# Gated cross-attention and feed-forward block: the gate's product from rounded parts, fewer repeats of a stand-in product, and new orders on all queues

## The chip, the cores and the metric

One core of a Trainium2 chip runs the whole kernel. The metric is the device time of one execution in microseconds (us); a median is taken over the runs. TensorE (PE) multiplies matrices, VectorE (DVE), ScalarE (ACT) and GpSimd (POOL) work element by element, and SyncE (SP) issues all transfers between memory and SBUF. PE writes its results to PSUM, which DVE and ACT can read.

## The reference

`x` is (4, 256, 256), the context is (4, 256, 64), there are 16 heads. In short:

```python
x = x + tanh(g0) * xattn(layernorm(x), ctx)      # rope, softmax over 256 keys, output projection
# then, with h = layernorm(x) (the last row of each batch makes the "thought"):
thought = layer_norm(h)[:, -1, :] @ agg_w + agg_b
for _ in range(4):
    t = gelu(layer_norm(thought) @ d1_w + d1_b)
    thought = thought + t @ d2_w + d2_b
broadcast = thought @ bc_w + bc_b
gate = sigmoid(h @ gate_w + gate_b)
x = x + tanh(g1) * layer_norm(h + gate * broadcast)
```

## The kernel before

The 1024 rows are cut into eight units `u` of 128 rows. The first four (`mixed`) hold 32 rows of each batch, the last four 128 rows of one batch. All work is cut into named steps: `("gq", U, j)` makes the folded queries of two units, `("smax", u, j)` the row maxima of the scores, `("st", u, g, lb)` the scores with keys as rows, `("pv", u, g)` probabilities times values, `("ctxT", u, half)`, `("out", u)` and `("out_rest", u)` the projection, `("y_stats", u)`, `("y_norm", u)`, `("yT", u)` and `("gate", u)` the gate of the feed-forward part, and `("f_y", u)`, `("f_pre", u)`, `("f_norm", u)` the end of a unit. The thought runs beside them: `c_stats`, `c_norm`, `thoughtT`, `agg`, then `up`, `down`, `downT` four times, `bc` and `bc_rows`. The first stage folds the weights (`wkcqT`, `qrT`, `qk`, `foldAT`, `foldA`, `woT`, `foldB`).

The order of the work is written out by hand: the table `SLOTS` gives every step a place on each of the five engines, and each engine goes through its own list in that order. A step that has nothing to do on an engine is skipped there. Nothing overtakes on an engine, so a step that waits holds back everything behind it. PSUM has four rings of two banks each (`max_ring`, `score_ring`, `ctx_ring`, `misc_ring`); a step of a ring starts when the step two before it has been read out.

A product that needs more than one rounding is made from parts: ACT copies the PSUM result to a rounded tile of type float32r (`..._hi`), DVE subtracts that from the PSUM result (`..._lo`), and PE takes three float32r products (`split_product`, L1180 to L1182). The gate's product is a plain float32 one (L1393): ACT copies the transposed `y` to `yT` (L917), and PE multiplies it by `gate_w` in two matmuls, which the trace shows as four.

`("keep", 0)` stands between `gate` 6 and `yT` 7 at the end of PE's list: `KEEP` = 12 products of 512 columns whose result nobody reads (L1379). SP's list holds the transfers: `q_hi_load` (u) copies a part of the queries inside SBUF once ACT has made it (L754), `load_x_rest` brings the last four units of `x` (L697), `load_g` two scalars (L711, L712), `load_small` six vectors (L714 to L719), `load_ffn` the three matrices `gate_w`, `agg_w` and `bc_w`. GpSimd turns the context (`kv_rope`, L804 to L809) batch by batch; `("kvT", i)` on PE needs two batches of it. POOL's list begins with a clearing of `q_hi` (L794).

Of the kernel before, what the change touches and what calls it, by code (L numbers as in the profile page):

```python
# [25 lines left out]
P = 128  # L26
# [20 lines left out]
KEEP = 12  # L47
# [59 lines left out]
        "up": (207, 238, 270, 295),
        "down": (223, 251, 279, 302),
        "downT": (225, 255, 283, 305),
        "bc": (319,),  # L110
        "bc_rows": (331, 332, 333),
        "f_y": (278, 306, 346, 348, 349, 389, 396, 418),
        "f_pre": (347, 357, 364, 384, 400, 402, 412, 420),
        "keep": (416,),
        "f_norm": (350, 380, 387, 393, 404, 413, 419, 422),
    },
    "dve": {
        "load_ident": (18,),
        "load_wkcq": (4, 10, 12, 20, 23, 28, 72, 116),
        "load_wqr": (8, 57, 73, 99),  # L120
        "load_wkr": (3,),
        "load_wq": (15, 24, 37, 58),
        "load_x": (19, 56),
        "load_x_rest": (234,),
        "load_rope": (17,),
        "load_ctx": (42,),
        "load_wo": (87, 128),
        "load_wkckv": (32,),
        "load_g": (80,),
        "load_small": (78,),  # L130
        "load_vec": (6,),
        "load_ffn": (249,),
        "wkrT": (29, 81),
        "kv_rope": (7,),
        "g_tanh": (169,),
        "kvT": (5, 36),
        "vecT": (93,),
        "wkcqT": (0, 2, 13, 16, 21, 33, 35, 39),
        "qrT": (11, 34, 40, 46),
        "qk": (1, 66, 71, 107),  # L140
        "foldAT": (9, 26, 52, 53),
        "foldA": (41, 43, 55, 61),
# [309 lines left out]
def gated_cross_attention_ffn(nc, t, out):  # L452
# [16 lines left out]
    with ExitStack() as ctx:  # L469
# [138 lines left out]
        def bank(e):  # L608
            return ps[:, place[e], :]
# [886 lines left out]
```

## Time and profile before

| what | value |
| --- | --- |
| median of 3 runs | 220.31 us (218.21 to 220.58) |
| the profiled execution's own time | 219.66 us |
| its span, first to last instruction | 217.9 us |
| busy share: PE, DVE, ACT, POOL | 92%, 79%, 48%, 36% |
| mean granted clock of PE | 0.981 |

The span is what the trace can show; 1.8 us of the execution's own time lie around it. Matmuls are pipelined: a matmul of 256 columns of type float32r is shown with 0.28 us, but the next one starts 0.12 us after it, so the step between starts is what it costs.

### The profile page before, as it was taken

What the parts mean: (1) busy time and instruction counts of PE and PEld (TensorE: products, weight loads), DVE (VectorE), ACT (ScalarE), POOL (GpSimd) and SP (SyncE); (2) the same over time, 40 slices, a digit from 0 to 9 for tenths busy, and PEclk for the clock granted to TensorE, in tenths of its full rate; (3) what the DMA queues carried; (4) which work ended last, traced back from release to release, by engine and by line L of the source; (5) the groups of instructions that cost most, each with busy time, mean ns of one, the idle gap of its engine ahead of it and who ended that gap; (6) DMA issues with size and microseconds to landing.
All of it is one profiled execution on the core that took longest, in us unless ns stands there. A gap on an engine that the chain in (4) does not pass through costs nothing.

```text
span 217.9 us, 6292 instructions
## 1 busy us (share of the span) xinstructions
PE 200.5 (92%) x2533; PEld 175.0 (80%) x2533; DVE 171.1 (79%) x407; ACT 104.0 (48%) x191; POOL 77.4 (36%) x161
## 2 busy tenths in 40 slices
PE   7699999889999998989999999999999999998950
PEld 5477988768789997878889878898987898897930
DVE  4166489989977799999697699686955798899785
ACT  2375676447458264336516565546544443615120
POOL 8960020023998529897300110000400204334072
PEclk9999999999999999999999999999999799999995
DMA  6999980719005846000000520001204000000001
GB/s 155 249 280 314 288 247 2 194 39 257 5 5 132 232 118 131 0 3 3 3 3 0 130 70 3 0 3 40 67 0 99 3 11 17 27 26 27 20 28 48
DMA packets 21716, 17.87 MB, mean 82 GB/s; under 512 B 5524, under 2 KB 19892, under 8 KB 21688
## 3 DMA queue, kind: packets, MB, share of 16 engines
q1 hardware_dynamic: 21688, 17.47, 31.4%
q8 instruction: 20, 0.33, 0.7%
q14 instruction: 8, 0.07, 0.1%
HBM read 12.16 MB, written 1.05 MB: 61 GB/s over the span
## 4 chain that ended last, share of the span: by engine, by line
PE 56%; DVE 25%; POOL 6%; issue 5%; DMA 3%; ACT 3%; POOLq 0%; SPq 0%; DVEq 0%; ACTq 0%
PE ps L1344 6%; PE ps L1331 5%; PE ps L1312 5%; PE ps L1333 5%; DVE row_max L1032 5%; PE ps L1180 4%; PE ps L1182 4%; PE ps L1181 4%; DVE q_split L1026 3%; DMA x<-in_x 3%; DVE q_split L1024 3%; PE ps L1393 3%; PE ps L1354 3%; PE ps L1436 2%; PE ps L1425 2%
## 5 line engine op out<-in xcount | busy, mean ns | idle before, releaser
L911 ACT ACTIVATE probs<-ps 128x512 f32<-128x512 f32 x64 | 36.5, 595 | 32.9 <-PE ps L1333 32.4
L817 POOL TENSOR_SCALAR var_eps<-mean_var 128x1 f32<-128x1 f32 (+1 forms) x29 | 7.3, 252 | 119.2 <-DVE mean_var L949 118.9
L1032 DVE TENSOR_REDUCE row_max<-ps 128x2 f32<-128x512 f32 x64 | 42.5, 681 | 2.7 <-PE ps L1312 2.3
L1344 PE MATMUL ps<-kv,probs 128*64 128x65 f32 x1024 | 34.9, 227 | 0.0
L1344 PEld LDWEIGHTS ps<-kv,probs 128*64 128x64 f32 x1024 | 32.4, 140 | 2.5 <-issue 1.7
L1331 PE MATMUL ps<-q_hi,kv_lo 128*128 128x512 f32 x64 | 27.7, 433 | 0.0
L1312 PE MATMUL ps<-kv_hi,q_split 128*128 128x256 f32 x128 | 26.0, 299 | 1.4 <-DVE q_split L1026 0.7
L1333 PE MATMUL ps<-q_split,kv_hi 128*128 128x512 f32 x64 | 25.5, 399 | 0.0
L1312 PEld LDWEIGHTS ps<-kv_hi,q_split 128*128 128x128 f32 x128 | 20.0, 189 | 4.3 <-issue 1.3
L1180 PE MATMUL ps<-xT_lo,A_hi 128*128 128x256 f32 x64 | 18.8, 293 | 0.9 <-DVE q_split L1026 0.7
L1180 PE MATMUL ps<-B_lo,ctxT_hi 128*128 128x256 f32 x64 | 18.6, 291 | 0.1
L818 POOL TENSOR_TENSOR rstd<-var_eps,minus_half 128x1 f32<-128x1 f32 (+1 forms) x29 | 17.5, 602 | 2.4
L914 ACT ACTIVATE ctxT_hi<-ps 128x512 fp32r<-128x512 f32 x16 | 9.6, 600 | 18.1 <-PE ps L1354 18.0
L1182 PE MATMUL ps<-xT_hi,A_lo 128*128 128x256 f32 x64 | 18.1, 282 | 0.0
L1182 PE MATMUL ps<-B_hi,ctxT_lo 128*128 128x256 f32 x64 | 18.1, 282 | 0.0
L1181 PE MATMUL ps<-xT_hi,A_hi 128*128 128x256 f32 x64 | 18.1, 282 | 0.0
L1181 PE MATMUL ps<-B_hi,ctxT_hi 128*128 128x256 f32 x64 | 18.1, 282 | 0.0
L897 ACT ACTIVATE q_split<-ps 64x512 fp32r<-64x512 f32 x16 | 9.4, 589 | 13.8 <-PE ps L1182 13.8
L1045 DVE TENSOR_TENSOR ctxn<-ps,prob_sum_inv 128x256 f32<-128x256 f32 x32 | 13.6, 425 | 1.1
L1180 PEld LDWEIGHTS ps<-xT_lo,A_hi 128*128 128x128 f32 x64 | 12.2, 190 | 1.9 <-DVE q_split L1026 1.5
L1049 DVE TENSOR_TENSOR ctxT_lo<-ps,ctxT_hi 128x512 fp32r<-128x512 f32 x16 | 11.0, 686 | 3.3 <-ACT ctxT_hi L914 3.2
L1331 PEld LDWEIGHTS ps<-q_hi,kv_lo 128*128 128x128 f32 x64 | 12.3, 193 | 1.2
(151 smaller groups left out, 436.8 us busy)
## 6 DMA issues: line engine op xcount, KB each, us to landing
q_hi<-q_split SPq DMA_DIRECT2D x16, 256.0 KB, 4.4
wq<-in_L_xattn_Wq SPq DMA_DIRECT2D x4, 512.0 KB, 8.6
wo<-in_L_xattn_Wo SPq DMA_DIRECT2D x2, 1024.0 KB, 10.9
w_rest<-in_L_ffn_d_w SPq DMA_DIRECT2D x2, 1024.0 KB, 5.7
wkcq<-in_L_xattn_w_kc_q SPq DMA_DIRECT2D x8, 192.0 KB, 4.6
out_x<-fin SPq DMA_DIRECT2D x8, 128.0 KB
wqr<-in_L_xattn_W_qr SPq DMA_DIRECT2D x4, 192.0 KB, 5.3
x<-in_x SPq DMA_DIRECT2D x8, 64.0 KB, 6.0
```

The lines of the kernel that those rows point to most:

```text
L818: pool.tensor_tensor(rstd[0:rows, n:n + 1], var_eps[0:rows, n:n + 1], minus_half[0:rows, :], ALU.pow).then_inc(rstd_made, 1)
L911: act.activation(probs[:, n % PROBS_BUFS, lb, :], bank(e), ACT.Exp).then_inc(free[place[e]], 1)
L1032: dve.reduce_max(row_max[:, s % 2, 2 * j:2 * j + 2], bank(e).rearrange("p (h l) -> p h l", h=2), AX.X).then_inc(free[place[e]], 1)
L1045: dve.tensor_tensor(dst, r[:, :, 0:DC], prob_sum_inv[:, :].unsqueeze(2).to_broadcast([P, HG, DC]), ALU.mult).then_inc(free[place[e]], 1)
L1049: dve.tensor_tensor(ctx_cols(ctxT_lo, e), ctx_from(e), ctx_cols(ctxT_hi, e).bitcast(F32), ALU.subtract).then_inc(free[place[e]], 1)
L1180: pe.matmul(dst, a_hi, b_lo, start=first, stop=False)
L1181: pe.matmul(dst, a_hi, b_hi, start=False, stop=False)
L1182: return pe.matmul(dst, a_lo, b_hi, start=False, stop=last)
L1312: ins = pe.matmul(bank(e)[:, i * S:(i + 1) * S], q_split[s // 2 % 2][:, c:c + P], kv_hi2[:, kv_batch(s, j // 2), :], start=True, stop=True)
L1331: pe.matmul(bank(e), kv_lo[:, b, ls], q_hi[:, u % 2, g * HG * P:(g + 1) * HG * P], start=True, stop=False)
L1333: pe.matmul(bank(e), kv_hi2[:, b, ls], q_split[U % 2][:, q], start=False, stop=True).then_inc(done, 1)
L1344: ins = pe.matmul(bank(e)[q:q + 64, hh * (DC + 1):(hh + 1) * (DC + 1)], probs[:, n % PROBS_BUFS, lb, hh * P + q:hh * P + q + 64], kv1[:, k ...
```

## The change

The gate's product is made by `split_product` as the others are. ACT rounds `gate_w` once (128x512) and each transposed `y` (128x256), DVE makes the rest of both. `KEEP` goes from 12 to 5. `bc_w` is loaded into the tile of `agg_w`, once `agg` has been taken, at SP's place of `down` 1. `row_pick` shrinks: the rows of the broadcast are picked by a column of the identity matrix, repeated. And all five lists of `SLOTS` have new orders. With steps left out that do nothing on an engine, their beginnings and ends are:

```
SP before: load_ctx load_ident load_rope load_wkcq:0.0 load_wqr:0 load_wkcq:0.1 ... load_wo:0 load_wq:2
           load_wq:3 load_x:1 load_wkckv load_wo:1 q_hi_load:0 load_x_rest shiftT:0 (d1_w) q_hi_load:1
           shiftT:1 load_g load_small q_hi_load:2 (d2_w) (last rows) shiftT:2 load_ffn q_hi_load:3 ...
SP after:  load_wkcq:0.0 load_rope load_ctx load_wqr:0 load_ident load_wkcq:0.1 ... load_x:1 load_wo:0
           load_wq:2 load_wq:3 load_wkckv load_wo:1 q_hi_load:0 load_g load_x_rest shiftT:0 (d1_w)
           load_small q_hi_load:1 shiftT:1 load_ffn q_hi_load:2 (d2_w) (last rows) shiftT:2 q_hi_load:3 ...
PE before: wkcqT:0.0 wkcqT:0.1 wkcqT:1.0 kvT:0 qrT:0 wkrT:0 wkrT:1 wkcqT:1.1 kvT:1 qk:0 wkcqT:2.0 qrT:1 ...
PE after:  wkcqT:0.0 kvT:0 wkcqT:0.1 wkcqT:1.0 wkrT:0 qrT:0 wkrT:1 wkcqT:1.1 wkcqT:2.0 kvT:1 qk:0 qrT:1 ...
DVE before, start of the queries:
           gq:0.0 qrT:3 woT:1 gq:0.1 x_stats:2 x_stats:3 x_norm:2 foldA:2 smax:0.0 smax:0.2 foldA:3 x_norm:3
DVE after: x_stats:2 woT:1 gq:0.0 x_stats:3 x_norm:2 gq:0.1 x_norm:3 foldA:2 smax:0.0 woT:3 foldA:3
DVE before, end:
           pv:7.2 pv:7.3 ctxT:7.1 f_pre:5 f_norm:4 out_rest:7 y_stats:7 f_y:6 gate:6 y_norm:7 f_pre:6
           f_norm:5 gate:7 f_y:7 f_pre:7 f_norm:6 f_norm:7
DVE after: pv:7.2 pv:7.3 yT:6 f_norm:4 ctxT:7.1 f_pre:5 f_y:6 out_rest:7 y_stats:7 gate:6 y_norm:7
           f_pre:6 yT:7 f_norm:5 gate:7 f_y:7 f_pre:7 f_norm:6 f_norm:7
```

PE's end is the same but for the number of repeats: `pv` 7.3, `yT` 6, `ctxT` 7.1, `out` 7, `out_rest` 7, `gate` 6, `keep`, `yT` 7, `gate` 7. On DVE `yT` 0 stands behind `y_stats` 1, ahead of `smax` 3.7. In code:

```diff
-KEEP = 12
+KEEP = 5
...
                 if name == "yT":
                     filled(act, e)
-                    act.activation(yT[:, :, :].rearrange("p k q -> p (k q)"), bank(e)[:, 0:KB * P], ACT.Copy
-                                   ).then_inc(free[place[e]], 1)
+                    if e[1] == 0:
+                        act.wait_ge(gate_w_in, 16)
+                        act.activation(gate_parts[:, :, 0, :], gate_w[:, :, :], ACT.Copy).then_inc(gate_hi_made, 1)
+                    act.activation(yT_hi[:, :, :].rearrange("p k q -> p (k q)"), bank(e)[:, 0:KB * P], ACT.Copy
+                                   ).then_inc(hi_done, 1)
...
+                if name == "yT":
+                    if e[1] == 0:
+                        dve.wait_ge(gate_w_in, 16)
+                        dve.wait_ge(gate_hi_made, 1)
+                        dve.tensor_tensor(gate_parts[:, :, 1, :], gate_w[:, :, :], gate_parts[:, :, 0, :].bitcast(F32),
+                                          ALU.subtract).then_inc(gate_lo_made, 1)
+                    dve.wait_ge(hi_done, split_n[e])
+                    dve.tensor_tensor(yT_lo[:, :, :].rearrange("p k q -> p (k q)"), bank(e)[:, 0:KB * P],
+                                      yT_hi[:, :, :].rearrange("p k q -> p (k q)").bitcast(F32), ALU.subtract
+                                      ).then_inc(free[place[e]], 1)
...
                 if name == "gate":
                     u = e[1]
-                    pe.wait_ge(gate_w_in, 16)
+                    if u == 0:
+                        pe.wait_ge(gate_lo_made, 1)
                     taken(pe, ("yT", u))
                     for kb in range(KB):
-                        ins = pe.matmul(bank(e)[:, 0:D], yT[:, kb, :], gate_w[:, kb, :], start=(kb == 0),
-                                        stop=(kb == KB - 1))
+                        ins = split_product(bank(e)[:, 0:D], yT_hi[:, kb, :], yT_lo[:, kb, :], gate_parts[:, kb, 0, :],
+                                            gate_parts[:, kb, 1, :], kb == 0, kb == KB - 1)
```

## Rows read from the trace of the kernel before

**Rows 1.** The page's chain that ended last, shares by engine.
```profile
PE 56%; DVE 25%; POOL 6%; issue 5%; DMA 3%; ACT 3%; POOLq 0%; SPq 0%; DVEq 0%; ACTq 0%
```
**Rows 2.** Busy time by stretch (length, then each engine's), and the granted clock.
```profile
12.60:32.00 19.40, 19.12 (x220) 15.89 (x221) 12.32 (x27) 12.60 (x25) 3.06 (x9) 1.00 1.09 296
32.00:60.00 28.00, 26.01 (x242) 21.94 (x241) 26.73 (x49) 15.28 (x27) 8.55 (x18) 1.00 0.38 99
60.00:97.00 37.00, 35.48 (x448) 32.29 (x446) 31.94 (x72) 17.23 (x34) 27.89 (x54) 1.00 0.38 91
97.00:178.00 81.00, 79.59 (x1183) 70.91 (x1184) 62.71 (x170) 41.83 (x72) 12.86 (x29) 0.98 0.12 29
178.00:202.00 24.00, 23.16 (x349) 20.43 (x348) 21.49 (x59) 10.10 (x22) 8.49 (x16) 1.00 0.08 25
```
**Rows 3.** PE's timeline at the opening: start, us, line, operation, idle before.
```profile
6.10 0.66 PE L1218 MATMUL ps<-consts,wkcq 128*96 128x128 f32 x4 [0.66 <-DMA wkcq<-in_L_xattn_w_kc_q]
...
9.48 0.65 PE L1197 MATMUL ps<-consts,kv 128*65 128x128 f32 x4 [0.62 <-POOL kv L809]
...
13.87 0.69 PE L1218 MATMUL ps<-consts,wkcq 128*96 128x128 f32 x4
14.48 1.09 PE L1229 MATMUL ps<-wkcqT,wqr 96*64 96x128 f32 x16
```
**Rows 4.** The chain that ended last, 30 to 60 us: start, us, what.
```profile
38.90 6.75 DMA x<-in_x
```
**Rows 5.** SP's timeline: the issues of q_hi's first part and load_g.
```profile
37.46 1.40 SPq L754 DMA_DIRECT2D q_hi<-q_split  x2
...
62.88 0.59 SPq L711 DMA_DIRECT2D g_raw<-in_g_xattn  x1
63.51 0.43 SPq L712 DMA_DIRECT2D g_raw<-in_g_ffn  x1
```
**Rows 6.** DVE's timeline around the load of x's rest.
```profile
45.67 0.43 DVE L948 BATCH_NORM_STATS2 bn<-x 128x6 f32<-128x256 f32 x1 [0.60 <-DMA x<-in_x]
```
**Rows 7.** Groups by line: products, then subtractions and copies, mean ns.
```profile
L1045 DVE TENSOR_TENSOR ctxn<-ps,prob_sum_inv 128x256 f32<-128x256 f32 x32 | 13.6, 425 | 1.1
L1049 DVE TENSOR_TENSOR ctxT_lo<-ps,ctxT_hi 128x512 fp32r<-128x512 f32 x16 | 11.0, 686 | 3.3 <-ACT ctxT_hi L914 3.2
```
**Rows 8.** PE's timeline, 187 to 218 us: split products, then the end.
```profile
193.66 0.28 PE L1181 MATMUL ps<-B_hi,ctxT_hi 128*128 128x256 f32 x1
193.78 0.28 PE L1182 MATMUL ps<-B_hi,ctxT_lo 128*128 128x256 f32 x1
...
196.84 1.02 PE L1393 MATMUL ps<-gate_w,yT 128*128 128x256 f32 x4
197.70 0.60 PE L1354 MATMUL ps<-consts,ctxn 128*128 128x128 f32 x4
...
205.62 3.14 PE L1379 MATMUL ps<-q_split,kv_hi 128*128 128x512 f32 x12
208.60 0.38 PE L1385 MATMUL ps<-consts,y 128*128 128x128 f32 x2
209.54 1.10 PE L1393 MATMUL ps<-gate_w,yT 128*128 128x256 f32 x4 [0.56 <-ACT yT L917]
```
**Rows 9.** DVE's timeline at the end.
```profile
202.68 0.69 DVE L1049 TENSOR_TENSOR ctxT_lo<-ps,ctxT_hi 128x512 fp32r<-128x512 f32 x1 [1.44 <-ACT ctxT_hi L914]
...
205.66 0.48 DVE L1057 SCALAR_TENSOR_TENSOR x<-ps,g_tanh,x 128x256 f32<-128x256 f32 x1
...
208.09 0.43 DVE L1158 SCALAR_TENSOR_TENSOR gt<-gt,bc_all 128x256 f32<-128x256 f32 x1 [0.30 <-ACT gt L923]
...
210.75 0.48 DVE L1083 SCALAR_TENSOR_TENSOR gt<-ps,rstd,gate_b 128x256 f32<-128x256 f32 x1 [0.19 <-PE ps L1393]
```
**Rows 10.** Busy time and granted clock where it fell.
```profile
168.00:169.00 1.00, 1.00 (x33) 1.00 (x30) 0.78 (x2) 0.04 (x1) 0.00 (x0) 0.74 0.73 227
169.00:171.70 2.70, 2.70 (x32) 2.39 (x30) 2.53 (x9) 0.00 (x0) 1.55 (x4) 0.50 0.03 6
```

More of the change, by code:

```diff
@@ L114 @@
-        "keep": (416,),
-        "f_norm": (350, 380, 387, 393, 404, 413, 419, 422),
+        "load_wkcq": (2, 5, 14, 16, 31, 32, 37, 101),
+        "load_wqr": (0, 22, 74, 282),
+        "load_wkr": (94,),
+        "load_wq": (4, 23, 87, 92),
+        "load_x": (25, 119),
+        "load_x_rest": (100,),
+        "load_rope": (3,),
+        "load_ctx": (6,),
+        "load_wo": (64, 109),
+        "load_wkckv": (180,),
+        "load_g": (13,),
+        "load_small": (24,),
+        "load_vec": (76,),
@@ L116 @@
+        "keep": (413,),
+        "f_norm": (350, 352, 386, 390, 417, 419, 420, 422),
     },
     "dve": {
[L118 to L142, printed above, removed]
-        "woT": (47, 48, 64, 68, 70, 85, 94, 96),
-        "foldB": (82, 98, 106, 108),
-        "x_stats": (14, 25, 50, 51, 100, 102, 167, 180),
@@ new lines @@
+        "load_wo": (2, 60),
+        "load_wkckv": (31,),
+        "load_g": (13,),
+        "load_small": (3,),
+        "load_vec": (68,),
+        "load_ffn": (306,),
+        "wkrT": (17, 72),
+        "kv_rope": (0,),
+        "g_tanh": (30,),
+        "kvT": (40, 43),
+        "vecT": (95,),
+        "wkcqT": (7, 18, 20, 28, 34, 46, 50, 51),
+        "qrT": (22, 37, 53, 56),
+        "qk": (6, 97, 103, 156),
+        "foldAT": (27, 36, 41, 85),
+        "foldA": (49, 57, 67, 74),
+        "woT": (47, 61, 69, 73, 89, 90, 94, 100),
@@ new lines @@
+        "load_wo": (18, 96),
+        "load_wkckv": (53,),
+        "load_g": (13,),
+        "load_small": (48,),
+        "load_vec": (109,),
+        "load_ffn": (343,),
+        "wkrT": (22, 27),
+        "kv_rope": (1,),
+        "g_tanh": (121,),
+        "kvT": (24, 36),
+        "vecT": (19,),
+        "wkcqT": (0, 9, 21, 31, 34, 38, 44, 72),
+        "qrT": (26, 39, 49, 54),
+        "qk": (37, 41, 58, 63),
+        "foldAT": (40, 52, 66, 67),
+        "foldA": (43, 56, 70, 73),
+        "woT": (59, 68, 71, 74, 85, 92, 98, 209),
@@ new lines @@
+        "load_wo": (119, 211),
+        "load_wkckv": (23,),
+        "load_g": (4,),
+        "load_small": (11,),
+        "load_vec": (57,),
+        "load_ffn": (290,),
+        "wkrT": (24, 71),
+        "kv_rope": (6,),
+        "g_tanh": (10,),
+        "kvT": (3, 42),
+        "vecT": (200,),
+        "wkcqT": (8, 15, 18, 22, 27, 80, 86, 157),
+        "qrT": (17, 55, 81, 221),
+        "qk": (16, 61, 94, 239),
+        "foldAT": (56, 76, 108, 115),
+        "foldA": (36, 40, 46, 175),
@@ new lines @@
+        "load_wo": (70, 78),
+        "load_wkckv": (77,),
+        "load_g": (81,),
+        "load_small": (100,),
+        "load_vec": (44,),
+        "load_ffn": (134,),
+        "wkrT": (48, 63),
+        "kv_rope": (7,),
+        "g_tanh": (173,),
+        "kvT": (24, 54),
+        "vecT": (99,),
+        "wkcqT": (9, 17, 20, 22, 52, 66, 104, 153),
+        "qrT": (4, 16, 32, 36),
+        "qk": (6, 43, 67, 119),
+        "foldAT": (19, 23, 82, 88),
+        "foldA": (15, 18, 46, 86),
+        "woT": (26, 39, 101, 105, 107, 114, 280, 312),
@@ L380 @@
+        "f_y": (227, 254, 263, 313, 320, 389, 391, 413),
+        "f_pre": (255, 305, 307, 326, 373, 402, 408, 419),
+        "keep": (302,),
+        "f_norm": (380, 383, 386, 397, 409, 416, 417, 422),
     },
```

491 lines of the change are left out of this document (219 added, 272 removed), and 60 rows, old and new, of the table SLOTS.

## The prediction

> **What bounds the kernel now.** I read four views, in this order. The page's chain is PE's for 56% and DVE's for 25% [rows 1]: PE is the first limit, DVE the second, and no stall is large. The busy time by stretch says where each of them rules [rows 2]. From 12.6 to 32 us PE idles for 0.3 of 19.4 us while DVE idles for 7.1: PE alone sets the pace. From 32 to 60 DVE works 26.7 of 28 us and PE has 2.0 us of idle time: DVE sets it. After that PE is 96 to 98% busy; its idle time from 60 to 202 us is 37.0 - 35.5 + 81.0 - 79.6 + 24.0 - 23.2 = 3.8 us in all, and that is all that a better order can win there unless work goes away. DVE is close behind: 31.9 of 37 us up to 97, and 21.5 of 24 in the stretch from 178. Third, the timeline of the opening: PE transposes the first weights at 6.10 us and begins kvT 0 at 9.48, having waited for GpSimd's turned context [rows 3]. Fourth, the chain between 30 and 60 us: its longest piece by far is a transfer, x's last 512 KB, 6.75 us from 38.90 [rows 4], and DVE sat idle for it for 0.60 us [rows 6].
>
> **The opening: kvT 0 moves ahead of wkcqT 0.1 and 1.0.** Before, these two were done while PE would have waited for GpSimd anyway. In the new order PE does wkcqT 0.0, which ends at 6.76, and then stands before kvT 0 until about 9.45; GpSimd's list is unchanged up to there, so nothing brings the context sooner. Some 2.7 us of PE's time pass empty, where before there was work in them. Four such transposes take 14.48 - 13.87 = 0.61 us of PE [rows 3], so two steps put 1.2 us behind the wait. PE has 0.3 us of idle time up to 32 us to give back. By my walk through the new list, step after step with these durations, qk 0 and wkcqT 2.0 are both done at 15.6 instead of 14.5. I take +1.1 us, from 0.8 to 1.5. The other side of it: DVE had time to spare, and its new list does x_stats 2 before gq 0.0 (0.6 us, a statistic of 0.43 [rows 6] and its aggregate) and leaves less between foldA 2 and the queries. By the same walk gq 0.3 comes 0.8 us late instead of 1.1. So **+0.8 us** at 38 us.
>
> **load_g moves ahead of x's rest.** q_hi_load 0 waits for ACT's part of gq 0.3 and holds SP until 37.46; its two issues take 1.40 us, then x's rest is issued at 38.90. Now load_g's two issues stand between, 0.59 and 0.43 us [rows 5], with 0.04 between them. DVE needs that x at x_stats 4, and it already waited 0.60 us for it [rows 6]. The wait grows by what is put in front: **+1.05 us**, in the stretch where DVE has no slack. Below: 0.3, if the transfer shortens when it starts apart from q_hi's; above: 1.5, if the 256 tiny pieces of load_g cost time on the DMA engines too. Contrary to the change's name I see nothing of x's rest loaded earlier; what moves ahead is load_x 1, for which nobody waits in the trace of before. load_small now precedes q_hi_load 1, some 3.7 us of issues, but st 1.0.0 needs that only after 65 us, and the copy would have been issued at 47.6: hidden, with over 8 us to spare.
>
> **The gate on PE.** A gate was two float32 matmuls, shown as four, from 196.84 to 197.70: 0.86 us. Split products start 0.12 us apart (193.66, 193.78), six of them take 0.72 us [rows 8]. That saves 0.14 us for each of eight gates: 1.1 us. Seven stand where PE sets the pace or nearly so: **-0.8 us**, between -0.3 and -1.1.
>
> **The gate on DVE and ACT.** Each gate adds a subtraction of 128x256, 0.42 us by the row of that size, and once one of 128x512, 0.69 us by its row [rows 7]: 8 x 0.42 + 0.69 = 4.1 us on DVE. The source of the second is in SBUF, for which I have no row; I take it as the same. Of the 4.1 us, 1.5 (gate_w's rest, yT 0 and 1) fall between 97 and 108 us, 0.4 at 130, and five times 0.42 after 178. DVE has 18.3 us of idle time from 97 to 178, but it is in order, and PE's slack is 1.4 us there. Bounds: nothing, if it all fits into DVE's gaps; 3.7 us, if DVE rules throughout. The row it is nearest to is the one from 97 to 178, where DVE is 77% busy: I take **+0.9 us** (a fifth of what falls before 178, half of what falls in the stretch at 178 where DVE is 90% busy, less what waits anyway). ACT's 0.6 us for gate_w lies in front of DVE's share, and ACT is half idle.
>
> **The end.** DVE waited 1.44 us before 202.68 for ctxT 7.1 [rows 9]; the new list puts yT 6 and f_norm 4 there (0.42 + 0.98), which fits. After it stand f_pre 5 and f_y 6, and out_rest 7 begins at about 205.2 instead of 205.66 [rows 9]. y_norm 7 is then done near 207.05. Before, twelve repeats from 205.62 kept PE until 208.6, 0.23 us each, and y 7 had to wait for them [rows 8]; five end at 206.9 and hold up nobody. But the gate now needs DVE as well: yT 7's subtraction stands behind f_pre 6, which begins at 208.09 [rows 9] less the 0.7 that it gains, and takes 1.56. So y's rest is made at 209.4, the product ends 0.14 us sooner after its operands, and gate 7 on DVE begins at 210.5 instead of 210.75 [rows 9]: **-0.25 us** of the 1.6 that the repeats give up. The gain at this place is eaten by a wait for DVE behind f_pre 6. Bounds: -0.9 (DVE takes yT 7 at once) and +0.4.
>
> Everything else (bc_w at down 1, about 35 us before bc; the smaller row_pick, the same ten matmuls) costs nothing while that cover lasts.
>
> **Sum.** 0.8 + 1.05 - 0.8 + 0.9 - 0.25 = +1.7 us, against the profiled execution's 219.66 us. The new orders of the middle move many steps by one to three places with the same work. I can't walk all of them, and they can win up to the 3.8 us of PE's idle time; I take 0.4 for them. That gives 219.66 + 1.3 = **221.0 us**. The profiled execution lies 0.65 us below the median of the three runs (220.31), so this is 0.3% above that median. A measurement of this kernel can tell about 1% from no change, that is below 218.1 or above 222.5.
>
> **Rivals.**
>
> *The orders win (faster).* The middle's idle time of PE is recovered to three quarters (-2.9 us), the gate saves its full 1.1 us, and DVE's additions fit into its 18.3 us of gaps. The opening still costs 0.8 and x's rest is late by 0.3: 219.66 - 2.9 - 1.1 - 0.25 + 1.1 = 216.5, say 216.8. For it: PE has hardly a wait that a name could be put to, and small waits are what orders mend. Against: DVE is as busy, and it gets more work.
>
> *The loss at the opening is given back.* From 32 us DVE rules, and if its own list is the true limit, PE's 1.1 us vanish in PE's 2.0 us of idle time there; only x's rest counts: 219.66 + 0.5 - 0.8 + 0.9 - 0.25 - 0.5 = 219.5.
>
> *The clock falls in the new gap (slower).* PE's clock is at 2.4 GHz from the first transposes on. It fell to 1.2 GHz once in the middle: 0.74 of full between 168 and 169, 0.50 up to 171.7, while PE was shown as wholly busy [rows 10], right after the ten products of bc_rows, which use 4 of 128 rows. Now PE stands empty for 2.7 us at the opening, with one step of transposes ahead of it. If the clock falls there and stays low as long as it did in the middle, 3.4 us pass at half rate, of which 1.7 are lost: 222.7. It decides if PE's products between the warming ones and 9.5 us no longer hold the clock. With five repeats in place of twelve the last gate is open to the same thing, for 0.7 us more. The Trainium skill, TensorE: Matmul & The Clock Gate, Part 1, calls the throttled state the default and says that activity releases it, so that idle gaps bring it back; by that rule the new gap and the shorter `keep` both speak against this change. The trace agrees only half: its one fall came with PE busy.
>
> *DVE becomes the bound (slower).* If DVE's 3.7 us before the last unit count in full while PE's saving is worth nothing: 219.66 + 1.85 + 3.7 - 0.25 - 1.0 = 224.0. It decides where DVE is already near 90% busy (60 to 97 us: 86%; from 178: 90%), and would not at 77% [rows 2].
>
> **How the numbers follow.** The forecast has 36%, the winning orders 24%, the loss given back 17%, the clock 13%, DVE as the bound 10%. From these: below 218.1 lie the winning orders and a bit of the third case, 0.27; above 222.5 most of the clock's case, DVE's, and the upper end of the forecast's own (219 to 223), 0.29; between them 0.44. The range reaches from 216.5 to 223.8; it leaves about one in ten out on each side.
>
> **What would show it.** In the trace after: PE idle from about 6.8 to 9.4 us; x_stats 4 on DVE with a wait of 1.3 us or more for x in place of 0.60, beginning near 47.5 us; six products of 0.12 us to a gate; DVE's busy time 4 us higher; at the end yT 7's rest right behind f_pre 6, with PE waiting for it; the clock at 1.0 in the opening. I am wrong if GpSimd's context is there earlier than 9.4, if x's rest lands no later, or if PE's idle time from 60 to 202 us shrinks by more than 1 us.

## The result, and the profile after

The kernel after takes **222.01 us** (median of 4 runs, 221.06 to 222.85), against 220.0 us for the kernel before in the same comparison. The ratio is **1.0124** (95% interval 1.0083 to 1.0165): slower by 1.24%, some 2.7 us, and between 1.8 and 3.6 us by its interval. The two medians lie 2.0 us (0.9%) apart, inside the same interval; the text goes by the ratios. The forecast was 221.0 us and a change within 1%; the range held the time. By the ratio the case that came is the one with a chance of 0.29, slower by over 1%, though the interval reaches below 1% and 222.01 lies under the 222.5 us that the prediction had set for that case. Each ratio in this text leaves out the runs that lie more than 1.5% above the fastest of their own kernel, which are 7 of 12 of a_both_back, 4 of 12 of a_fp32_kvT_warm7, one of 12 each of a_kvT_back, a_fp32_gate and a_fp32_kvT_back, and none of the others.

The page of the kernel after, its chain by engine and the busy time by stretch (columns as in [rows 2]). The traced execution has a span of 223.2 us, 2 to 4 us over the spans of the four timed runs (219.3 to 221.1), and its clock is low in three stretches of 3.41 us (at 9.7, 156.4 and 173.5 us) where that of [rows 10] is low in one; what is peculiar to this execution is set apart below.

```profile
PE 203.0 (91%) x2542; PEld 176.0 (79%) x2542; DVE 172.5 (77%) x416; ACT 104.3 (47%) x192; POOL 77.7 (35%) x161
PE 47%; DVE 30%; issue 6%; ACT 5%; POOL 5%; DMA 4%; SPq 1%; POOLq 0%; DVEq 0%
```
```profile
12.60:32.00 19.40, 18.81 (x233) 15.85 (x232) 10.61 (x24) 13.17 (x27) 2.41 (x7) 0.99 1.09 288
32.00:60.00 28.00, 25.46 (x218) 21.11 (x215) 26.12 (x46) 16.66 (x30) 7.48 (x16) 1.00 0.48 117
60.00:97.00 37.00, 36.31 (x466) 31.75 (x467) 31.14 (x72) 16.58 (x31) 26.08 (x51) 1.00 0.27 73
97.00:178.00 81.00, 78.60 (x1171) 69.98 (x1171) 61.71 (x171) 39.87 (x69) 16.61 (x35) 0.96 0.13 32
178.00:202.00 24.00, 23.95 (x313) 21.29 (x311) 22.30 (x58) 10.70 (x22) 5.54 (x10) 1.00 0.08 22
```

Against [rows 1, 2]: PE's share of the chain fell from 56 to 47% and DVE's rose from 25 to 30%. PE's idle time from 60 to 202 us is 0.69 + 2.40 + 0.05 = 3.1 us in place of 3.8. These windows don't hold the same work in both; between the same two row maxima, the 25th and the 52nd, it is 2.0 us in place of 2.9, so the new orders did close gaps, in spite of DVE's new work. In the opening DVE does 10.6 us of work up to 32 us where it did 12.3: everything there comes later.

**PE's opening** (timeline; columns as in [rows 3]), and the granted clock around it:

```profile
1.44 4.63 PE L1204 MATMUL ps<-B_hi 128*128 128x256 f32 x10 [1.44 <-DVE B_hi L975]
7.08 0.69 PE L1236 MATMUL ps<-consts,wkcq 128*96 128x128 f32 x4 [1.01 <-DMA consts<-in_consts]
9.48 0.99 PE L1215 MATMUL ps<-consts,kv 128*65 128x128 f32 x4 [1.72 <-POOL kv L814]
10.27 1.92 PE L1236 MATMUL ps<-consts,wkcq 128*96 128x128 f32 x8
```
```profile
9.00:10.00 1.00, 0.52 (x3) 0.52 (x4) 0.00 (x0) 0.00 (x0) 0.90 (x3) 0.83 1.18 181
10.00:13.00 3.00, 3.00 (x17) 2.42 (x15) 1.30 (x3) 0.59 (x1) 2.39 (x8) 0.50 1.11 268
13.00:14.00 1.00, 1.00 (x17) 0.85 (x16) 0.00 (x0) 0.93 (x2) 0.80 (x2) 0.97 1.10 346
```

The order did what was read from it: kvT 0 begins at 9.48 as before, behind a wait of 1.72 us for GpSimd, with wkcqT 0.1 and 1.0 behind it. Two things were not in the sum (the second was one of its rivals). The first transposes begin at 7.08 and not at 6.10, having waited 1.01 us for the identity matrix, which SP now loads behind four other steps. And the granted clock is 0.50, the lower level of 1.2 GHz, from 9.65 to 13.06 us: the eight transposes at 10.27 are shown with 1.92 us, where four took 0.69 at the full clock.

A third thing was not in the sum either. What PE waits for up to 36 us, behind kvT 0 (waits view: total, times, longest):

```profile
PE ps L1281 <- ACT AT L884: 0.6, 2, 0.3
PE ps L1271 <- ACT qk L881: 0.3, 1, 0.3
PE ps L1330 <- DVE q_split L1034: 0.2, 1, 0.2
```

That is 1.03 us between kvT 0 and the first row maximum. The kernel before has no such wait there, and all ten traces with the new orders have these four.

**x's last part:** the chain's row, SP's issues, and the statistic on DVE that waits for it ([rows 4 to 6] before).

```profile
44.11 4.74 DMA x<-in_x
```
```profile
40.31 1.39 SPq L759 DMA_DIRECT2D q_hi<-q_split  x2
41.75 1.10 SPq L713 DMA_DIRECT2D g_raw<-in_g_xattn  x1
42.89 1.17 SPq L714 DMA_DIRECT2D g_raw<-in_g_ffn  x1
44.11 1.16 SPq L699 DMA_DIRECT2D x<-in_x  x1
```
```profile
48.87 0.43 DVE L956 BATCH_NORM_STATS2 bn<-x 128x6 f32<-128x256 f32 x1 [1.19 <-DMA x<-in_x]
```

load_g's two issues took 1.10 and 1.17 us on SP behind q_hi's, where they took 0.59 and 0.43 in [rows 5], so x's rest is issued 2.4 us after q_hi's end. But it then lands in 4.74 us, not 6.75. DVE waits 1.19 us where it waited 0.60.

**The gate and the end:** the new groups on DVE, then PE's last gate product, then DVE ([rows 7 to 9] before).

```profile
L1089 DVE TENSOR_TENSOR yT_lo<-ps,yT_hi 128x256 fp32r<-128x256 f32 x8 | 3.3, 413 | 0.0
L1086 DVE TENSOR_TENSOR gate_parts<-gate_w,gate_parts 128x512 fp32r<-128x512 f32 x1 | 0.8, 790 | 0.0
```
```profile
211.44 1.31 PE L1397 MATMUL ps<-q_split,kv_hi 128*128 128x512 f32 x5
212.88 0.41 PE L1403 MATMUL ps<-consts,y 128*128 128x128 f32 x2
215.06 0.35 PE L1198 MATMUL ps<-gate_parts,yT_hi 128*128 128x256 f32 x1 [1.76 <-DVE yT_lo L1089]
```
```profile
208.45 0.69 DVE L1057 TENSOR_TENSOR ctxT_lo<-ps,ctxT_hi 128x512 fp32r<-128x512 f32 x1 [0.18 <-ACT ctxT_hi L919]
...
213.04 0.42 DVE L1176 SCALAR_TENSOR_TENSOR gt<-gt,bc_all 128x256 f32<-128x256 f32 x1 [0.30 <-ACT gt L931]
...
214.52 0.39 DVE L1089 TENSOR_TENSOR yT_lo<-ps,yT_hi 128x256 fp32r<-128x256 f32 x1
...
216.11 0.48 DVE L1101 SCALAR_TENSOR_TENSOR gt<-ps,rstd,gate_b 128x256 f32<-128x256 f32 x1 [0.29 <-PE ps L1200]
```

yT 7's rest stands behind f_pre 6 (213.04 to 214.52), and PE waits 1.76 us for it. From ctxT 7.1's rest to the last gate on DVE it is 216.11 - 208.45 = 7.66 us; in [rows 9] it was 210.75 - 202.68 = 8.07.

**Where the 2.7 us lie.** DVE takes 64 row maxima in both kernels, so they are marks that can be laid side by side. The table is worked out from the starts of the 1st, 25th, 52nd and 64th of them in each trace (us); "low" is a stretch with the clock at 0.50.

| trace | to 1st | 1st-25th | 25th-52nd | 52nd-64th | 64th-end | low ahead of 15 us |
| --- | --- | --- | --- | --- | --- | --- |
| before | 32.48 | 43.2 | 76.2 | 27.9 | 38.1 | none |
| b_x_ahead | 32.79 | 42.5 | 76.2 | 27.9 | 38.1 | none |
| b_kvT_ahead | 34.81 | 42.5 | 76.2 | 27.9 | 38.1 | 9.0-12.4 |
| b_gate_split | 32.36 | 43.1 | 78.2 | 27.8 | 40.1 | none |
| after | 35.42 | 43.7 | 76.4 | 30.1 | 37.6 | 9.7-13.1 |
| a_g_back | 35.77 | 43.1 | 76.4 | 27.4 | 37.6 | up to 13.8 |
| a_kvT_back | 33.67 | 43.3 | 76.4 | 27.4 | 37.6 | none |
| a_both_back | 34.84 | 43.1 | 76.5 | 26.0 | 37.6 | 8.2-11.6 |
| a_ident_kvT_back | 34.51 | 43.1 | 76.5 | 27.6 | 38.1 | 10.0-13.4 |
| a_fp32_gate | 35.84 | 43.2 | 75.4 | 27.6 | 36.9 | 10.1-13.5 |
| a_fp32_kvT_back | 34.21 | 43.2 | 75.4 | 27.5 | 36.9 | none |
| a_fp32_kvT_warm7 | 34.63 | 43.2 | 75.4 | 26.2 | 36.9 | none |
| a_fill | 35.61 | 43.8 | 76.4 | 27.5 | 38.3 | 7.9-11.3 |
| a_fill_warm7 | 34.52 | 43.1 | 76.5 | 28.3 | 37.6 | none |

The 30.1 of the kernel after holds two things. PE waits there for the copy of `shift`, which landed 3.48 us after its issue at 152.66 and 1.85 us after it in a_kvT_back; then the clock is low from 156.42 to 159.84, in a stretch that no other trace has:

```profile
156.28 0.63 PE L1349 MATMUL ps<-q_hi,kv_lo 128*128 128x512 f32 x1 [1.02 <-DMA q_hi<-shift]
```

a_fill_warm7 has the same wait with 0.78 us and no second low stretch (28.3). With the 27.4 of a_kvT_back in its place, the loss is 2.9 in the opening, 0.5 and 0.2 after it, less 0.5 and 0.5: 2.6 us. Nearly all of it is made before the first query is scored.

### The profile page after: what moved, and what is told of

Same layout as the page of the kernel before. It is cut to its first block, busy times and chain, and to the rows that moved or that the text cites. A ratio compares the mean times of both kernels' runs of the same rounds, so it can differ in the third digit from the quotient of the medians.

```text
span 223.2 us, 6321 instructions
## 1 busy us (share of the span) xinstructions
PE 203.0 (91%) x2542; PEld 176.0 (79%) x2542; DVE 172.5 (77%) x416; ACT 104.3 (47%) x192; POOL 77.7 (35%) x161
## 3 DMA queue, kind: packets, MB, share of 16 engines
HBM read 12.15 MB, written 1.05 MB: 59 GB/s over the span
## 4 chain that ended last, share of the span: by engine, by line
PE 47%; DVE 30%; issue 6%; ACT 5%; POOL 5%; DMA 4%; SPq 1%; POOLq 0%; DVEq 0%
PE ps L1362 7%; PE ps L1198 5%; PE ps L1330 5%; PE ps L1200 5%; PE ps L1199 5%; DVE row_max L1040 4%; PE ps L1349 4%; PE ps L1351 4%; DVE bn L956 3%; DVE ctxn L1053 3%; DVE q_split L1034 2%; DVE q_split L1032 2%; DMA x<-in_x 2%; PE ps L1372 2%; PE ps L1454 2%
## 5 line engine op out<-in xcount | busy, mean ns | idle before, releaser
L1362 PE MATMUL ps<-kv,probs 128*64 128x65 f32 x1024 | 35.7, 228 | 0.0
L1362 PEld LDWEIGHTS ps<-kv,probs 128*64 128x64 f32 x1024 | 33.0, 142 | 3.6 <-issue 2.7
L1349 PE MATMUL ps<-q_hi,kv_lo 128*128 128x512 f32 x64 | 27.5, 430 | 1.1 <-DMA q_hi<-shift 1.0
L1330 PE MATMUL ps<-kv_hi,q_split 128*128 128x256 f32 x128 | 26.9, 305 | 1.4 <-DVE row_max L1040 0.8
L1349 PEld LDWEIGHTS ps<-q_hi,kv_lo 128*128 128x128 f32 x64 | 12.4, 194 | 2.8 <-issue 1.3
```

The lines of the kernel that those rows point to most:

```text
L1330: ins = pe.matmul(bank(e)[:, i * S:(i + 1) * S], q_split[s // 2 % 2][:, c:c + P], kv_hi2[:, kv_batch(s, j // 2), :], start=True, stop=True)
L1349: pe.matmul(bank(e), kv_lo[:, b, ls], q_hi[:, u % 2, g * HG * P:(g + 1) * HG * P], start=True, stop=False)
L1362: ins = pe.matmul(bank(e)[q:q + 64, hh * (DC + 1):(hh + 1) * (DC + 1)], probs[:, n % PROBS_BUFS, lb, hh * P + q:hh * P + q + 64], kv1[:, k ...
```

## The experiments

Each ratio is that of the runs to the kernel before in the same comparison, with its 95% interval. In the names a_ is the kernel after with an edit, b_ the kernel before. Orders are edited by a small addition to the function that makes the plan, which takes a step out of an engine's list and puts it ahead of another:

```diff
+MOVES = (("pe", ("kvT", 0), ("wkrT", 0)),)
...
-    return [entry for _, entry in sorted(at)]
+    plan = [entry for _, entry in sorted(at)]
+    for eng, step, ahead_of in MOVES:
+        if eng == engine:
+            plan.remove(step)
+            plan.insert(plan.index(ahead_of), step)
+    return plan
```

**a_kvT_back: kvT 0 back behind wkcqT 0.1 and 1.0** (the tuple above, on the kernel after).

> The changed kernel with kvT 0 put back behind the first three weight transposes on PE, all else as changed (its own ratio is 1.0124, about 2.7 us). If the opening is what costs, with the clock that falls in its gap in the changed kernel's trace (9.7 to 13.1 us), this wins back 0.8 to 2.5 us: ratio 1.001 to 1.009, the first row maximum on DVE near 32.5 us instead of 35.4, and the clock at 1.0 through the opening. If VectorE's added work is the cost, the ratio stays at 1.011 to 1.014, with the first row maximum earlier all the same. If the opening's loss is absorbed where VectorE rules, the lead is gone by 50 us.

Measured: 1.0031 (0.9994 to 1.0069). PE's opening in its trace:

```profile
6.65 2.06 PE L1246 MATMUL ps<-consts,wkcq 128*96 128x128 f32 x12 [1.02 <-DMA consts<-in_consts]
9.48 0.65 PE L1225 MATMUL ps<-consts,kv 128*65 128x128 f32 x4 [0.77 <-POOL kv L824]
```

All twelve transposes are done while GpSimd turns the context, the clock stays at full, and the first row maximum comes 1.75 us sooner. One step moved by two places is worth 0.0093, or 2.0 us, of the 2.7; by the intervals of the two ratios it is 0.004 to 0.015. The first row maximum came at 33.67 and not near the expected 32.5, so the opening has a loss besides this step's.

**b_kvT_ahead: the same move on the kernel before**, `("pe", ("kvT", 0), ("wkcqT", 0, 1))`.

> The kernel before with kvT 0 moved ahead of wkcqT 0.1 on PE, nothing else. If the step alone costs what it won back in the changed kernel (0.9%), the ratio is 1.005 to 1.010; the two transposes behind the wait are 1.2 us (0.5%), the rest would be a clock that falls in some executions. If it needs the late identity or the other new orders to hurt, 0.998 to 1.003.

Measured: 1.0093 (1.0056 to 1.0131), the same size from the other side.

```profile
6.12 0.66 PE L1228 MATMUL ps<-consts,wkcq 128*96 128x128 f32 x4 [0.23 <-DMA wkcq<-in_L_xattn_w_kc_q]
9.47 1.12 PE L1207 MATMUL ps<-consts,kv 128*65 128x128 f32 x4 [2.69 <-POOL kv L819]
```
```profile
9.00:12.00 3.00, 2.53 (x12) 2.33 (x12) 0.52 (x1) 0.00 (x0) 2.76 (x8) 0.50 1.15 219
```

Here the gap is the 2.7 us of the prediction, and the clock falls before it ends (low from 8.99 to 12.40). No other part of the change is in this kernel: the move alone does it. The first row maximum comes 2.33 us later than before and the 25th 1.65 later: 0.7 us is won back in between, where DVE no longer waits for x (x's rest landed 5.11 us after its issue in this trace, 6.75 before).

**a_g_back: load_g back ahead of load_small**, `("sp", ("load_g",), ("load_small",))`.

> The changed kernel with load_g put back behind x's rest. If load_g in front of x's rest costs its two issues (they took 1.10 and 1.17 us there, not 0.59 and 0.43), VectorE's wait at x_stats 4 falls from 1.19 us to about 0.1 and the ratio to 1.005 to 1.008. If the rival holds, that VectorE catches up behind it anyway, the wait falls and the ratio stays within 0.2% of 1.0124.

Measured: 1.0117 (1.0076 to 1.0158), 0.0007 less than the kernel after. SP and DVE in its trace:

```profile
42.12 1.10 SPq L709 DMA_DIRECT2D x<-in_x  x1
```
```profile
48.54 0.43 DVE L966 BATCH_NORM_STATS2 bn<-x 128x6 f32<-128x256 f32 x1 [0.49 <-DMA x<-in_x]
```

x's rest is issued right behind q_hi's, and DVE's wait falls from 1.19 to 0.49, not to the 0.1 that was expected. In the trace that gives back 0.5 us up to the 25th row maximum; in the time it can't be told from nothing. Its clock was low from the start to 13.8 us, so its opening is no evidence.

**b_x_ahead: x's rest ahead of q_hi_load 0 in the kernel before**, `("sp", ("load_x_rest",), ("q_hi_load", 0))`.

> The kernel before with x's rest issued ahead of q_hi_load 0, so 10 us earlier. The wait of 0.60 us at x_stats 4 goes for good; by the prediction's account of that stretch this is worth up to 0.6 us, ratio 0.997 to 1.000. If VectorE catches up behind that wait anyway, as load_g's case suggests (1.0117 against 1.0124), 1.000; if the transfer then holds back q_hi's, whose copy st 0.0.0 waits for, up to 1.005.

Measured: 1.0001 (0.9976 to 1.0025).

```profile
45.29 0.42 DVE L958 BATCH_NORM_STATS2 bn<-x 128x6 f32<-128x256 f32 x1
```

The wait of [rows 6] is gone altogether, and the time is the same; the interval leaves room for a gain of 0.5 us. The trace doesn't show the 0.60 us made up for further on: from the 1st to the 25th row maximum it takes 42.5 us and not 43.2, and the later columns are those of before. Its first row maximum came 0.3 us later, with PE waiting 0.36 us for a piece of wkcq. So the wait for x looks like a part of the bound in the traces, and its worth, 0.5 us or less, is too small for the ratio.

**a_both_back: both steps back.**

> Both steps put back. If the two orders are the cause of the whole loss, the ratio is 0.994 to 1.002; if the gate's parts on VectorE or the other new orders cost as well, it stays at 1.004 or above. If the two losses cover each other, it is no lower than the lower of the single ones.

Measured: 0.9998 (0.9953 to 1.0043), from five of its twelve runs; the median of all twelve is 221.05 us, 0.8% above the kernel before, with spans from 215.5 to 222.5. In its trace the clock is low from 8.2 to 11.6 us, behind a wait for the identity matrix until 7.5 us. It is inconclusive: the spread is wider than what it should tell apart.

**a_ident_kvT_back: kvT 0 back, and SP loads the identity matrix ahead of the turning tables**, `("sp", ("load_ident",), ("load_rope",))`.

> The changed kernel with kvT 0 put back on PE and the identity matrix issued second on SP instead of fifth. The changed kernel and the two with kvT 0 back waited for the identity (consts) until 6.65 to 7.54 us, and the clock fell to 0.5 at 8.2 us in one of them; the kernel before begins at 6.10. If the late identity is the second half of the opening's loss, PE begins near 6.1, no execution has the clock low before 13 us, the runs lose their upper cluster (221.5 to 221.9) and the ratio is 0.995 to 1.001. If it doesn't matter, the ratio stays at 1.003 with the same two clusters.

Measured: 1.0083 (1.0053 to 1.0112), worse than kvT 0 back alone (1.0031) and outside both of the expected values.

```profile
5.86 0.96 PE L1247 MATMUL ps<-consts,wkcq 128*96 128x128 f32 x4
7.71 1.42 PE L1247 MATMUL ps<-consts,wkcq 128*96 128x128 f32 x8 [0.89 <-DMA wkcq<-in_L_xattn_w_kc_q]
```

The first transposes came 0.8 us sooner and gave nothing, because the next pieces of wkcq landed only by 7.71; the clock was low from 10.0 to 13.4. The identity matrix was not what the opening lacked. Why it became worse stays open; its low stretch is one candidate.

**b_gate_split: the kernel before's orders with the new gate.** The kernel after's code with the `SLOTS` of before, the eight DVE steps of yT put by hand to where their operand is ready, and `KEEP` at 12.

```diff
-KEEP = 5
+KEEP = 12
...
+MOVES = (("dve", ("yT", 0), ("up", 0)), ("dve", ("yT", 1), ("smax", 4, 3)), ("dve", ("yT", 2), ("ctxT", 3, 0)),
+         ("dve", ("yT", 3), ("ctxT", 6, 0)), ("dve", ("yT", 4), ("ctxT", 6, 1)), ("dve", ("yT", 5), ("f_pre", 4)),
+         ("dve", ("yT", 6), ("ctxT", 7, 1)), ("dve", ("yT", 7), ("f_norm", 5)))
```

> The new gate alone: the changed code with the orders of before, VectorE's part of yT placed by hand, 12 repeats. By the prediction's terms -0.8 us on PE, +0.9 us on VectorE, and at the end about +1 us (yT 7's rest waits behind f_pre 6 and the repeats still hold PE): ratio 1.000 to 1.006. If VectorE's 4.1 us count in full, 1.010 to 1.015; if only PE's saving counts, 0.995.

Measured: 1.0252 (1.021 to 1.0295), 5.5 us slower than before and above even the 1.010 to 1.015 that was expected for DVE's 4.1 us counting in full. The traced execution is a quick one of this kernel (221.6 us, where its timed runs have spans from 221.6 to 223.7), only 3.7 us over that of before. The table has 2.0 us of it from the 25th to the 52nd row maximum, where four of the nine subtractions lie, and 2.0 in the tail with the other five. At the end PE waits again for yT 7's rest behind f_pre 6:

```profile
213.38 0.36 PE L1215 MATMUL ps<-gate_parts,yT_hi 128*128 128x256 f32 x1 [1.26 <-DVE yT_lo L1106]
```

So the new gate costs more in the old lists than in the new ones (below): 2.0 + 2.0 us against 1.0 + 0.7 by the marks, 5.5 against 1.8 by the ratios. The places of DVE's eight steps were picked by hand, and no other placing was run.

**a_fp32_gate: the new orders with the old gate**, yT copied by ACT alone, the gate two float32 products, `KEEP` at 5.

```diff
-SPLIT = ("kvT", "xT", "foldA", "foldB", "gq", "ctxT", "yT")
+SPLIT = ("kvT", "xT", "foldA", "foldB", "gq", "ctxT")
...
-                        ins = split_product(bank(e)[:, 0:D], yT_hi[:, kb, :], yT_lo[:, kb, :], gate_parts[:, kb, 0, :],
-                                            gate_parts[:, kb, 1, :], kb == 0, kb == KB - 1)
+                        ins = pe.matmul(bank(e)[:, 0:D], yT[:, kb, :], gate_w[:, kb, :], start=(kb == 0),
+                                        stop=(kb == KB - 1))
```

> The changed kernel with the gate's plain float32 product in its orders, so without VectorE's 4.1 us and with 1.1 us more on PE. If VectorE's part is a cost here as it was with the orders of before (1.0252), the ratio falls from 1.0124 to 1.000 to 1.007, and PE's wait of 1.76 us for yT 7's rest at the end goes. If the new orders have hidden it, the ratio stays at 1.010 to 1.014.

Measured: 1.0040 (1.0018 to 1.0062), so the gate costs 0.0084, or 1.8 us, in the new orders (0.004 to 0.013 by the two intervals). The table has it in the two stretches that hold gates: 76.4 - 75.4 = 1.0 and 37.6 - 36.9 = 0.7. PE's idle time in them is 1.1 instead of 2.0 us and 8.7 instead of 9.8, so the loss is time in which PE stands still. It also shows what the orders win by themselves against the kernel before: 76.2 - 75.4 = 0.8 and 38.1 - 36.9 = 1.2 us.

**a_fill: stand-in products in the gap ahead of kvT 0.** Before its wait for the turned context PE multiplies zeros, with the order of the steps untouched.

```diff
+FILL = 4
...
                 if name == "kvT":
+                    for _ in range(FILL if e[1] == 0 else 0):
+                        pe.matmul(bank(e)[:, 0:D], B_hi[:, 0, 0:P].bitcast(F32), B_hi[:, 1, :].bitcast(F32),
+                                  start=True, stop=True)
                     pe.wait_ge(kv_made, 2 * e[1] + 2)
```

> The kernel after, with four stand-in products of zeros (float32, 128x256, as the warming ones) on PE between its first transposes and its wait for the turned context, so that the gap of 1.7 to 2.7 us ahead of kvT 0 is filled with work that gives nothing. Theory 1 (the empty stretch lets the clock fall a little later, and that is most of what the opening lost): the granted clock stays at 1.0 from its first rise on, the first row maximum on DVE comes near 33.8 us in place of 35.4, and the ratio falls from 1.012 to about 1.005. Theory 2 (the order of the steps itself costs, whatever PE does in the gap): the first row maximum stays at or above 35 us and the ratio at 1.010 to 1.014; the products could even delay kvT 0 by up to 0.3 us. Theory 3 (the fall is counted from what comes after the gap, the transposes, not from the gap): a low stretch is there in spite of the products.

Measured: 1.0131 (1.0082 to 1.018). The timeline, then the clock:

```profile
7.33 0.69 PE L1240 MATMUL ps<-consts,wkcq 128*96 128x128 f32 x4 [1.97 <-DMA consts<-in_consts]
7.85 3.56 PE L1214 MATMUL ps<-B_hi 128*128 128x256 f32 x8
11.21 0.66 PE L1219 MATMUL ps<-consts,kv 128*65 128x128 f32 x4
```
```profile
7.00:8.00 1.00, 0.67 (x5) 0.67 (x6) 0.00 (x0) 0.00 (x0) 0.84 (x4) 0.95 1.19 265
8.00:11.00 3.00, 3.00 (x9) 2.35 (x8) 0.00 (x0) 0.59 (x1) 2.76 (x8) 0.50 1.17 204
```

The low stretch is there in spite of the products, but it doesn't speak for theory 3 either, as it began at 7.9 us, with the products and ahead of the transposes behind them, and it stayed with PE busy without a break. In this trace the clock had first risen at 4.49. In all six traces whose clock rose and fell again in the opening, it fell 3.41 us after its first rise, with PE empty for 1.4 to 2.6 us between the two (1.97 here). The four products took twice as long (3.4 us, where 1.7 is an estimate from the pace of those in a_fill_warm7) and pushed kvT 0 to 11.21. What stood in front was the other empty stretch, 1.97 us before 7.33, for the identity matrix.

**a_fill_warm7: both empty stretches filled**, seven warming products in place of five and three more ahead of kvT 0.

```diff
-WARM = 5
+WARM = 7
+FILL = 3
```

> The kernel after, its order of steps untouched, with both empty stretches of PE's opening filled by stand-in products of zeros: seven warming products in place of five (up to the identity matrix) and three more ahead of the wait for kvT 0. Theory 1 (PE's empty stretches let the clock fall, and about 1.7 us of the opening's loss are that; in the run with only the second stretch filled the clock fell right after the first one): no granted clock under 1.0 ahead of 15 us, kvT 0 at 9.4 to 9.8 us, the first row maximum on DVE near 33.8 us (35.4 in the kernel after), ratio 1.003 to 1.007. Theory 2 (the clock falls in the opening whatever PE does, and the order is what costs): a low stretch is there, or the first row maximum is at 35 us without one, ratio 1.010 to 1.014.

Measured: 1.0127 (1.0096 to 1.0157). The timeline and the clock:

```profile
1.44 5.76 PE L1205 MATMUL ps<-B_hi 128*128 128x256 f32 x14 [1.44 <-DVE B_hi L976]
7.08 0.68 PE L1240 MATMUL ps<-consts,wkcq 128*96 128x128 f32 x4
7.60 1.46 PE L1214 MATMUL ps<-B_hi 128*128 128x256 f32 x6
9.50 0.65 PE L1219 MATMUL ps<-consts,kv 128*65 128x128 f32 x4 [0.44 <-POOL kv L815]
```
```profile
9.00:15.00 6.00, 5.56 (x62) 4.70 (x63) 2.64 (x6) 3.85 (x8) 4.11 (x11) 1.00 1.12 277
```

On the clock theory 1 holds in this trace: the empty stretches are down to 0.44 us and there is no low stretch; the first row maximum is at 34.52, 0.9 us sooner than 35.42, though later than the 33.8 of theory 1. On the time theory 2 holds: the ratio is that of the kernel after. The two intervals leave room for a gain of up to 1.1 us, so the 0.9 us of the trace are neither shown nor excluded in the time. Nothing that was run shows in the time that keeping the clock up in the opening wins anything.

**a_fp32_kvT_back: old gate and kvT 0 back, the other orders new. a_fp32_kvT_warm7: the same with `WARM = 7`.**

> The kernel after with two of its parts undone: the gate's product in plain fp32 again (no rounded parts, nothing of it on DVE or ACT but the copy of yT), and kvT 0 on PE back behind wkcqT 0.1 and 1.0. Theory 1 (the two losses are separate and add up: 0.84% for the gate, 0.93% for kvT 0): ratio 0.995, between 0.992 and 0.998, so somewhat faster than the kernel before, which would mean that the new orders alone are worth about 1 us. Theory 2 (the orders were made for the new gate, and without it the two gains overlap): ratio 1.000 to 1.003.

> As the one before it (fp32 gate, kvT 0 back), with seven warming products in place of five, so that PE has no empty time between them and its first transposes, which wait for the identity matrix until 6.6 to 7.5 us. Theory 1 (PE's empty time of about 1 us in front of the first transposes is what lets the clock fall in some executions): no low stretch ahead of 15 us, the same ratio as the one before or up to 0.5% less, and a narrower spread of the runs. Theory 2 (that wait is harmless): the same ratio, or 0.1 to 0.3% more where the identity comes before the warming products end.

Measured: 0.9972 (0.9935 to 1.0009) and 0.9973 (0.9936 to 1.001). In its trace the second has the full clock from 6.87 us to its last 5 us, but neither the time nor the spread that its theory 1 expected of it: its runs go from 217.64 to 223.46 us, those of the first from 216.81 to 220.84, and the median of all its twelve runs is that of the kernel before, 219.47. The two losses add up: 1.0124 - 0.0093 - 0.0084 is 0.9947, within the interval. a_fp32_kvT_back is the best version that was run, some 0.6 us under the kernel before, and it can't be told from it for certain. The end of its trace shows what the old gate spares there:

```profile
207.55 0.41 PE L1398 MATMUL ps<-consts,y 128*128 128x128 f32 x2
208.52 1.10 PE L1406 MATMUL ps<-gate_w,yT 128*128 128x256 f32 x4 [0.56 <-ACT yT L930]
```
```profile
210.09 0.48 DVE L1096 SCALAR_TENSOR_TENSOR gt<-ps,rstd,gate_b 128x256 f32<-128x256 f32 x1
```

From yT 7's transposes to the last gate on DVE it is 210.09 - 207.55 = 2.5 us; in the kernel after it is 216.11 - 212.88 = 3.2. The pair also prices a low stretch, since the first has one in the middle and the second none, with the same work around it (from 168.8 to 172.2 us, PE busy throughout in both):

```profile
168.80:172.20 3.40, 3.40 (x47) 3.28 (x43) 2.15 (x7) 0.39 (x2) 1.84 (x5) 0.51 0.10 27
```
```profile
168.80:172.20 3.40, 3.40 (x70) 3.16 (x66) 3.02 (x9) 1.22 (x4) 1.46 (x3) 1.00 0.24 74
```

47 products against 70, and 27.53 against 26.18 us from the 52nd to the 64th row maximum: 1.35 us for one low stretch, where half of 3.4 us would be 1.7. a_kvT_back and a_both_back, with and without a low stretch there, give nearly the same price: 27.43 against 26.03.

## Why the prediction was off in size and right in sign

The sum had the right sign and about half the size: +1.3 us predicted, +2.7 measured by the ratio (+2.0 by the medians). That it came this near is in part luck: the opening and the gate cost 2.1 and 1.7 us more than was priced, while the orders won more and load_g cost less. By its own steps:

- **The opening, +0.8 us predicted, +2.9 in the trace.** This is the step that failed, by its size. That moving kvT 0 costs is as predicted (a_kvT_back and b_kvT_ahead both give 0.0093, 2.0 us). How the 2.0 divide between the gap and the clock isn't settled. By the traces the clock has 0.9: 35.42 against a_fill_warm7's 34.52, both with the first transposes at 7.08. The low stretch lasted the 3.4 us that the rival "the clock falls in the new gap" had foreseen, and this price is half of its 1.7. By the time a_fill_warm7 won nothing with its clock up, so the 2.0 may as well be the order's alone. The gap would be 1.1 us if the clock has 0.9, near the +0.8; the traces alone, 34.52 against 33.67 to 34.63 for the kernels with kvT 0 back and no low stretch, put it between 0 and 0.85. What then remains, 2.9 - 2.0 = 0.9 us, the prediction had put at nothing. Its walk took the first transposes at 6.10 for granted, and they came at 6.65 to 7.54 in the traces with load_ident in its new place; and it had no waits behind kvT 0, where the new orders have 1.03 us of them for ACT and DVE. a_ident_kvT_back says that the load of the identity alone isn't the cause. The four waits are of the right size and in every trace of the new orders, but no run took them away.
- **"Given back": hardly.** The prediction let DVE win back 0.3 of 1.1 us up to 38 us. At the first row maximum the move costs 1.75 us (a_kvT_back) and 2.33 (b_kvT_ahead), at the 25th 2.1 and 1.65, so one trace gives 0.7 back and the other nothing, and the ratios have 2.0.
- **load_g, +1.05 us predicted.** The wait became 1.19 us, which is 0.60 + 0.59 and not 0.60 + 1.05; its lower bound was nearer: the transfer shortened from 6.75 to 4.74 us when it started apart. Some 0.5 us shows in the trace (a_g_back) and 0.0007 in the ratio, whose interval is far wider than either.
- **The gate, -0.8 on PE and +0.9 on DVE, so +0.1 predicted before the end; 1.8 us measured for the whole of it.** The durations were nearly right (0.41 us each, 0.79 for gate_w in place of 0.69; 0.12 between products). What was too small is the part of DVE's 4.1 us that lands on the path. From the 25th to the 52nd row maximum DVE does four of the steps (2.0 us), and the gate costs 1.0 net of the 0.4 that three gates save on PE: 1.4 of 2.0 are on the path. After the 64th it is 0.7 + 0.7 of 2.1. That is two thirds in both, if PE's saving counts in full, and the prediction had a fifth and a half. The 77% busy share told too little: PE stood still for 0.9 and 1.1 us more in these two stretches than with the old gate. The rival "DVE becomes the bound" was nearer on this term, and in the old lists it came true (b_gate_split). That rival's own sum has a term of -1.0 us that it doesn't explain.
- **The end, -0.25 us predicted, -0.41 measured** between the same two steps. The wait behind f_pre 6 was found where it was said to be (1.76 us). Without the new gate the tail wins 1.2 us and not 0.5; 0.7 are eaten there. Whether five repeats or the new list brings the 1.2 wasn't separated.
- **The orders of the middle, -0.4 predicted.** They are worth 0.8 from the 25th to the 52nd row maximum (a_fp32_gate). This half of the rival "the orders win" is true, and it was spent on the gate.
- DVE's new instructions are shown with 3.3 + 0.8 = 4.1 us, but its busy time rose by 1.4 only, from 171.1 to 172.5, and not by the 4 that were to be a sign: others are shown shorter (the last step of f_norm 485 ns in place of 530). A busy total was the wrong place to look for an added step.

The Trainium skill, TensorE: Matmul & The Clock Gate, Part 1, would have idle gaps bring the slow clock back. The traces bear that out as a tendency and no more. In the opening, all four with kvT 0 ahead and nothing in the gap were low (one of them up to 13.8 us), and the two with seven warming products had no low stretch there. But a_fp32_kvT_back stood empty for 1.78 us in one piece and kept the clock, while a_ident_kvT_back lost it at 10.0 us with gaps of 0.89 and 0.47 behind it. The same part of the Trainium skill's page says that the number of slow matmuls differs between executions of one kernel. The rise to the full clock lies anywhere from 4.49 to 13.8 us in these traces, so one trace's opening is a sample, and only the ratios over several runs decide.

## What to carry to other kernels

When a step with a late operand is moved ahead of steps that are ready, price the empty time, and then what the clock may do behind it: here the second was 0.9 us in the traces, as much as the first or more, and couldn't be found in the time. Price the whole beginning of every queue, each load's place included, and the small waits of the new order behind it; the first step to start is a term of the sum. Work added to the second engine was not hidden by its average idle share here: take the engine's own order around each added step.

## What the runs showed of the hardware that was not expected

- A low stretch of the clock between two full ones lasted 3.41 us each time, and in a_fill it began at 7.9 us with PE busy again for 0.6 us, after 1.97 us of standing empty. In the middle it cost 1.35 us (26.18 to 27.53), not the 1.7 of half its length.
- Two tiny loads of 0.5 KB took 1.10 and 1.17 us to issue right behind q_hi's two, but 0.59 and 0.43 in [rows 5], and the first took 0.35 in a_g_back, where they came behind another load.
- The same 512 KB took 4.2 to 4.7 us in the seven traces where they were issued 2.4 us behind q_hi's transfers, and 6.4 to 6.75 right behind them in four. Two traces don't fit: 5.11 right behind them in b_kvT_ahead, and 6.79 in b_x_ahead, where they were issued 10 us ahead of them.
- The subtraction for gate_w (128x512, from SBUF) took 774 to 791 ns in the new orders and 673 in b_gate_split; the like from PSUM has a mean of 684. So the place of the source isn't what makes it slow, and what does stays open.
